# An LSTM recurrence with side work on TensorE: side products cut into quarters, and the first half of the rows mixed three steps earlier

### What is the reference?

```python
# stage 0, per tile of 16 time steps: a causal convolution, two projections, a scan, an output product
conv = conv_b + sum(x_pad[:, k:k + L, :] * conv_w[k, 0] for k in range(K))    # K = 16 taps
proj = conv @ Wp + bp;  u = x @ Ws + bs                                      # 512 -> 128, 512 -> 64
state = decay * state + dt * softplus(b) * u;  y = tanh(c) * state
x = x + (y @ Wo + bo)                                                        # 64 -> 512
# stage 1: the LSTM, 512 dependent steps, H = 512
xW = x @ Wx + b
a = xW[t] + prev_h @ Wh
i, f, o = sigmoid(a[:, :3 * H]) in three parts;  g = tanh(a[:, 3 * H:])
next_c = f * prev_c + i * g;  next_h = o * tanh(next_c)
x = x + h
# stage 2 reads rows that are mixed with those of the step before, sorted to experts
xk = x + (xprev - x) * time_maa_k
```

### What does the change do?

`project`, `packed_inputs` and `outputs` take one feature block at a call in place of two; `turn_rows` takes two of its four blocks at a call and waits for the mixing of each block by itself. The semaphores that others wait for are raised after the second block of a pair, and after the fourth of the rows. The step tuples are changed so that the side work of TensorE stands in all steps but 2 and 5. The scaling and mixing of the first half of the rows moves from steps 4 and 5 to steps 1 and 2, and five of the convolution's instructions of a tile change their steps. Nothing that is computed changes. The code ahead of the first tile calls the same functions block by block, in the same order; its part of the diff is left out.

```diff
--- before.py
+++ after.py
@@ -221,11 +221,11 @@
     x_dram = ins["xT"]
     LOT, ENDS = 8, 4
     CONVS = KD * TAPS
-    CONV_AT = [[0, 5, 10, 15, 18, 21, 24, 28, 32], [0, 5, 10, 13, 17, 20, 23, 27, 32]]
-    PROJECT_AT, INPUTS_AT, PROJECT_NEXT_AT, OUTPUTS_AT = 1, (7, 10), 9, (10, 11)
-    XS_HIGH_AT, XS_LOW_AT, U_LOW_AT = (4, 8), (5, 9), 11
+    CONV_AT = [[0, 5, 10, 13, 18, 22, 25, 29, 32], [0, 5, 10, 13, 17, 20, 23, 27, 32]]
+    PROJECT_AT, INPUTS_AT, PROJECT_NEXT_AT, OUTPUTS_AT = (0, 1), (6, 7, 10, 11), (8, 15), (9, 11, 12, 12)
+    XS_HIGH_AT, XS_LOW_AT, U_LOW_AT = (4, 8), (5, 9), 12
     SOFT_AT, SCAN_AT, BLOCK_AT, SPLIT_AT, KEEP_X2_AT = 2, 4, (11, 12), (12, 13), (7, 15)
-    SCALE_AT, MIX_AT, TURN_AT, ROWS_AT = (4, 9), (5, 10), (6, 13), (7, 14)
+    SCALE_AT, MIX_AT, TURN_AT, ROWS_AT = (1, 9), (2, 10), ((3, 4), (13, 14)), (5, 14)
     LOW_AT = (13, 14)
     LAST_SCALE_AT, LAST_MIX_AT, LAST_TURN_AT, LAST_ROWS_AT = (1, 4, 9), (2, 5, 10), (3, 6, 11), (4, 7, 12)
 
@@ -409,17 +409,18 @@
     def tensor(pe):
         mm = nc.tensor.matmul
 
-        def project(m, q):
-
+        def project(m, k):
+
+            q = k // 2
             if isinstance(m, int) and m == 1:
                 pe.wait_ge(s["conv1_ready"], 2 * (q + 1))
             else:
                 pe.wait_ge(s["conv_done"], CONVS * by_vector(m) + CONVS // 2 * (q + 1))
-            if q == 0 and later(m, 1):
+            if k == 0 and later(m, 1):
                 pe.wait_ge(s["soft_abs"], m)
-            for k in (2 * q, 2 * q + 1):
-                last = mm(proj_ps, wp[:, k, :], conv[:, k, :], start=k == 0, stop=k == KD - 1)
-            last.then_inc(s["proj_part"], 1)
+            last = mm(proj_ps, wp[:, k, :], conv[:, k, :], start=k == 0, stop=k == KD - 1)
+            if k % 2 == 1:
+                last.then_inc(s["proj_part"], 1)
 
         def inputs(m, q):
             second = isinstance(m, int) and m == 1
@@ -434,20 +435,21 @@
                           stop=k == KD - 1)
             last.then_inc(s["u_part"], 1)
 
-        def packed_inputs(n, four, q):
-            m = n + 3
+        def packed_inputs(n, four, k):
+            m, q = n + 3, k // 2
             high, low = xs_of(n, four)
-            pe.wait_ge(s["xs_ready"], 2 * n + q + 1)
-            if q == 0:
+            if k % 2 == 0:
+                pe.wait_ge(s["xs_ready"], 2 * n + q + 1)
+            if k == 0:
                 pe.wait_ge(s["ws_ready"], 1)
                 pe.wait_ge(s["drive_ready"], m)
-            for k in (2 * q, 2 * q + 1):
-                left = [(ws_pack[:, k, :], high[:, k - 2 * q, :], u_pair),
-                        (ws_pack[:, k, 0:N_STATE], low[:, k - 2 * q, :], u_ps)]
-                for i in (0, 1) if k < KD - 1 else (1, 0):
-                    last = mm(left[i][2], left[i][0], left[i][1], start=k == 0 and i == 0,
-                              stop=k == KD - 1 and i == 0, skip_group_check=True)
-            last.then_inc(s["u_part"], 1)
+            left = [(ws_pack[:, k, :], high[:, k - 2 * q, :], u_pair),
+                    (ws_pack[:, k, 0:N_STATE], low[:, k - 2 * q, :], u_ps)]
+            for i in (0, 1) if k < KD - 1 else (1, 0):
+                last = mm(left[i][2], left[i][0], left[i][1], start=k == 0 and i == 0,
+                          stop=k == KD - 1 and i == 0, skip_group_check=True)
+            if k % 2 == 1:
+                last.then_inc(s["u_part"], 1)
 
         def convolve1(k):
 
@@ -458,28 +460,30 @@
                           start=i == 0, stop=i == TAPS - 1)
             last.then_inc(s["conv1_summed"], 1)
 
-        def outputs(m, q):
+        def outputs(m, k):
+            q = k // 2
             pe.wait_ge(s["y_high_ready"], 2 * m + 2)
             pe.wait_ge(s["y_ready"], m + 1)
             if later(m, 1):
                 pe.wait_ge(s["x1_ready"], 2 * m - 1 + q)
-            if q == 1 and later(m, 3):
+            if k == 2 and later(m, 3):
                 pe.wait_ge(s["rows_ready"], 2 * (m - 3) + 1)
-            for k in (2 * q, 2 * q + 1):
-                part = out_ps[q][:, (k - 2 * q) * LTILE:(k - 2 * q + 1) * LTILE]
-                mm(part, wo_pair[:, k * P:(k + 1) * P], y_pair, start=True, stop=False)
-                last = mm(part, wo_rest[0:OUT_ROWS, k * P:(k + 1) * P], y_high[0:OUT_ROWS], start=False, stop=True)
-            last.then_inc(s["out_done"], 1)
-
-        def turn_rows(m, u):
+            part = out_ps[q][:, (k - 2 * q) * LTILE:(k - 2 * q + 1) * LTILE]
+            mm(part, wo_pair[:, k * P:(k + 1) * P], y_pair, start=True, stop=False)
+            last = mm(part, wo_rest[0:OUT_ROWS, k * P:(k + 1) * P], y_high[0:OUT_ROWS], start=False, stop=True)
+            if k % 2 == 1:
+                last.then_inc(s["out_done"], 1)
+
+        def turn_rows(m, u, blocks):
 
             r = 2 * m + u
-            if later(m, 1) or u:
+            if 0 in blocks and (later(m, 1) or u):
                 pe.wait_ge(s["rows_ready"], r)
-            pe.wait_ge(s["mixed"], KD * (r + 1))
-            for k in range(KD):
+            for k in blocks:
+                pe.wait_ge(s["mixed"], KD * r + k + 1)
                 last = nc.tensor.transpose(rows_ps[:, k * P:(k + 1) * P], mix[:, k, :], ident)
-            last.then_inc(s["rows_turned"], 1)
+            if KD - 1 in blocks:
+                last.then_inc(s["rows_turned"], 1)
 
         def input_products(m, par, q):
             if q == 0:
...
@@ -550,19 +558,28 @@
                 if n == 0 and st == 0:
                     for q in range(2):
                         inputs(2, q)
-                    project(2, 0)
-                if ahead >= 2 and st == PROJECT_AT:
-                    project(n + 2, 1)
-                for m, u in rows_work(n, st, TURN_AT, LAST_TURN_AT):
-                    if u == 1 and ahead >= 2:
-                        pe.wait_ge(s["x1_ready"], 2 * (n + 3))
-                    turn_rows(m, u)
+                    for k in (0, 1):
+                        project(2, k)
+                if ahead >= 2 and st in PROJECT_AT:
+                    project(n + 2, 2 + PROJECT_AT.index(st))
+                if n == NLT - 1:
+                    for m, u in rows_work(n, st, (), LAST_TURN_AT):
+                        turn_rows(m, u, range(KD))
+                elif later(n, 1):
+                    for u in range(2):
+                        if st not in TURN_AT[u]:
+                            continue
+                        if u == 1 and ahead >= 2 and st == TURN_AT[u][0]:
+                            pe.wait_ge(s["x1_ready"], 2 * (n + 3))
+                        half = TURN_AT[u].index(st)
+                        turn_rows(n - 1, u, (2 * half, 2 * half + 1))
                 if ahead >= 3 and st in INPUTS_AT:
                     packed_inputs(n, four, INPUTS_AT.index(st))
-                if ahead >= 2 and st in OUTPUTS_AT:
-                    outputs(n + 2, OUTPUTS_AT.index(st))
-                if ahead >= 3 and st == PROJECT_NEXT_AT:
-                    project(n + 3, 0)
+                for k in range(KD):
+                    if ahead >= 2 and st == OUTPUTS_AT[k]:
+                        outputs(n + 2, k)
+                if ahead >= 3 and st in PROJECT_NEXT_AT:
+                    project(n + 3, PROJECT_NEXT_AT.index(st))
                 if not (ahead == 0 and st == LSTEPS - 1):
                     pe.wait_ge(s["h_ready"][0], t + 2)
                     pe.wait_ge(s["turned"][1], t + 1)
```

More of the change, by code:

```diff
@@ L512, in tensor @@
         convolve1(0)
-        project(0, 0)
+        for k in (0, 1):
+            project(0, k)
         inputs(0, 0)
         convolve1(1)
-        project(0, 1)
+        for k in (2, 3):
+            project(0, k)
         inputs(0, 1)
@@ L519, in tensor @@
         pe.wait_ge(s["steps"], 7)
-        for q in range(2):
-            outputs(0, q)
-        project(1, 0)
+        for k in range(KD):
+            outputs(0, k)
+        for k in (0, 1):
+            project(1, k)
         for q in range(2):
@@ L525, in tensor @@
         convolve1(3)
-        project(1, 1)
+        for k in (2, 3):
+            project(1, k)
         pe.wait_ge(s["wx_ready"], KD)
@@ L530, in tensor @@
             input_products(0, 0, q)
-        for q in range(2):
-            outputs(1, q)
+        for k in range(KD):
+            outputs(1, k)
         for q in range(NBLK // 2, NBLK):
@@ L572, in tensor @@
         tiles(pe, tile)
-        turn_rows(NLT - 1, 1)
+        turn_rows(NLT - 1, 1, range(KD))
     def scalar(act):
```

### What did one profiled run look like?

How to read it: one execution, slowest core, us unless ns; L and a number is a source line. 1 busy time by engine, 2 the same in 40 slices (tenths; PEclk the granted TensorE clock), 3 DMA queues, 4 the chain that set the end, 5 groups by cost and what they waited for, 6 DMA issues and landing times.

```text
span 3987.0 us, 107353 instructions
## 1 busy us (share of the span) xinstructions
PE 3840.0 (96%) x44162; PEld 2549.1 (64%) x44162; DVE 3058.6 (77%) x9981; ACT 1752.3 (44%) x5452; POOL 289.2 (7%) x345
## 2 busy tenths in 40 slices
PE   7999999999999999999999999999969999999996
PEld 6666666666666666666666666666548888888543
DVE  8888888888888888888888888886555555555598
ACT  5344444444344444444444444443335445444475
POOL 1100000000000000000000000000000000000353
PEclk9999999999999999999999999999989999999998
DMA  3611111112111111112111111111125545545674
GB/s 134 202 28 28 28 36 28 28 33 38 31 28 28 29 35 28 33 31 37 29 28 28 36 28 28 33 25 18 55 80 178 186 172 186 199 177 193 219 272 150
DMA packets 421694, 317.33 MB, mean 80 GB/s; under 512 B 298217, under 2 KB 331497, under 8 KB 418132
## 3 DMA queue, kind: packets, MB, share of 16 engines
q1 hardware_dynamic: 399488, 234.57, 22.6%
q0 software_dynamic: 17696, 66.79, 4.3%
q10 hardware_dynamic: 4020, 9.10, 0.6%
HBM read 210.03 MB, written 100.70 MB: 78 GB/s over the span
## 4 chain that ended last, share of the span: by engine, by line
PE 80%; DVE 14%; ACT 4%; issue 1%; DMA 1%; POOL 0%; DVEq 0%; ACTq 0%; POOLq 0%; SPq 0%
PE bank L500 39%; PE bank L1024 12%; PE bank L1025 10%; PE bank L1026 10%; PE bank L1125 5%; DVE buf L760 3%; DVE buf L861 2%; DVE buf L878 1%; PE bank L421 1%; ACT buf L716 1%; DVE buf L883 1%; ACT L591 1%; ACT L713 1%; DVE buf L872 1%; DVE buf L875 1%
## 5 line engine op out<-in xcount | busy, mean ns | idle before, releaser
L500 PE MATMUL bank<-buf,buf 128*16 128x256 f32 x32768 | 1867.4, 380 | 64.2 <-DVE buf L883 61.7
L500 PEld LDWEIGHTS bank<-buf,buf 128*16 128x16 f32 x32768 | 905.0, 97 | 870.2 <-DVE buf L883 96.3
L1024 PE MATMUL bank<-buf,buf 128*128 128x256 f32 (+1 forms) x3072 | 1037.6, 338 | 2.7 <-DVE buf L1330 1.5
L1025 PE MATMUL bank<-buf,buf 128*128 128x256 f32 (+1 forms) x3072 | 980.2, 319 | 0.0
L1026 PE MATMUL bank<-buf,buf 128*128 128x256 f32 (+1 forms) x3072 | 979.7, 319 | 0.0
L760 DVE SCALAR_TENSOR_TENSOR buf<-buf,buf,buf 128x256 f32<-128x256 f32 x1860 | 842.5, 480 | 0.0
L861 DVE STREAM_TRANSPOSE buf<-bank 128x256 f32<-128x256 f32 x1024 | 459.3, 449 | 389.9 <-PE bank L500 351.8
L713 ACT ACTIVATE buf<-buf 128x96 f32<-128x96 f32 x1024 | 292.2, 285 | 1051.6 <-DVE buf L866 1051.2
L1024 PEld LDWEIGHTS bank<-buf,buf 128*128 128x128 f32 x3072 | 580.3, 189 | 254.8 <-issue 210.2
L1026 PEld LDWEIGHTS bank<-buf,buf 128*128 128x128 f32 x3072 | 582.1, 189 | 43.5
L1025 PEld LDWEIGHTS bank<-buf,buf 128*128 128x128 f32 x3072 | 582.8, 190 | 41.3
(11 more groups left out here) (155 smaller groups left out, 2974.5 us busy)
## 6 DMA issues: line engine op xcount, KB each, us to landing
buf<-in_wk SPq DMA_DIRECT2D x16, 2048.0 KB, 11.3
buf<-in_wv SPq DMA_DIRECT2D x16, 2048.0 KB, 9.1
buf<-x_scratch SPq DMA_DIRECT2D x32, 1024.0 KB, 7.7
buf<-in_xT SPq DMA_DIRECT2D x62, 496.0 KB, 3.7
buf<-in_xB SPq DMA_DIRECT2D x32, 512.0 KB, 3.6
expert_in_scratch<-buf POOLq DMA_DIRECT2D x16, 1024.0 KB, 21.4
x_scratch<-buf SPq DMA_DIRECT2D x32, 512.0 KB, 9.4
buf<-expert_in_scratch SPq DMA_DIRECT2D x16, 1024.0 KB, 12.7
```

The costliest lines, as they stand in the source:

```text
L500: last = mm(gate_ps[hf][32 * j:32 * j + B, 0:HCOLS], hist[:, k, at_step(slot_at)], wh[:, k, j * GCOLS + hf * HCOLS:j * GCOLS + (hf + 1) * ...
L1024: nc.tensor.matmul(out, left[0], right[0], start=first, stop=False)
L1025: nc.tensor.matmul(out, left[0], right[1], start=False, stop=False)
```

### What were the times without the change?

| | |
|---|---|
| time, median of 3 runs | 3988.05 us (3987.64 to 3988.18) |
| the profiled execution's time | 3988.76 us |
| its span | 3987.0 us |
| TensorE busy (PE) | 3840.0 us (96%) |
| VectorE busy (DVE) | 3058.6 us (77%) |
| ScalarE busy (ACT) | 1752.3 us (44%) |
| share of the chain that ended last | PE 80%, DVE 14%, ACT 4% |
| line 500 (`recur`) in that chain | 39% of the span |
| mean granted TensorE clock | 0.993 |
| the tile that was looked at (1529.60 to 1619.05 us) | 89.45 us |

### What did the forecast say?

TensorE was taken to set the recurrence's pace, with about 1.43 us idle per tile; winning 1.35 us in each of some 28 tiles saves 38 us, about 1%, giving 3950 us, between 3940 and 3970.

### What happened to the run time?

The kernel now needs 1.2% less time.

The changed kernel takes 3941.43 us (median of 4 runs, 3939.33 to 3942.31), the kernel before 3987.85 us (3987.29 to 3988.18): a ratio of 0.9882, with a 95% interval from 0.9870 to 0.9894, or 46.4 us less. The execution profiled after the change took 3939.33 us, with a span of 3937.5 us. TensorE's last recurrent product begins at 2891.6 us there, and began at 2940.5 us before: 48.9 of the 49.5 us between the two spans are won in the recurrence.

A forecast was written before the change was run, and what follows sets the result against it.

The forecast's parts named there:

- A step without side work has no slack, so side work costs its length there: Recurrence: a bare step takes 5.2 us, hidden state just in time; step 1's four projection instructions cost their whole 0.87 us.
- The idle time lies in steps 0, 4, 6 and 15: TensorE in a tile: hidden state late by 0.34 us in step 0, 0.48 in 4, 0.49 in 6, some in 15.
- Its size, about 1.43 us a tile, of which 1.35 would be won: TensorE's idle time: tile of 89.45 us less 88.02 busy; 1.35 us won in each of some 28 tiles, 38 us.
- In step 4 the table loads of ScalarE hold the gates back: Step 4: two ScalarE table loads, 1.28 us each, delay the gates; TensorE idle 0.48 us there.
- The mixing makes step 6 late, and VectorE has room for it at step 2: VectorE's 0.96 us mixing ending step 5 delays step 6; at step 2 it replaces two convolution instructions, with some room.
- The prediction's rival, VectorE too full in step 2: VectorE lacks room, mixing delays the next transpose, tiles wait about 1.8 us, not 1.4; near 4000 us; slower: chance 0.03.
- Half of the transposes each into steps 3 and 4, since they fit into idle time: Steps 3 and 4: half the transposes moved there would fit into TensorE's idle time; step 4 had 0.48 us.
- Half a projection each into steps 15 and 0, since it fits: Steps 15 and 0: half a projection, about 0.43 us each, would fit into idle time, 0.34 us in step 0.

The follow-up runs named there:

- undivided pieces: Kernel before with only its step tuples changed: mixing at step 2, side products whole but moved, such as both first projections in step 15; 3943.03 us.
- mixing late: Changed kernel with first rows' scaling and mixing back at steps 4 and 5, old convolution order, their transposes at steps 6 and 7; 3968.84 us.

### Why was the prediction right, and where a term was too small?

The forecast was 3950 us, between 3940 and 3970, from 1.35 us saved in each of 28 tiles. The kernel took 3941.43 us, 46.4 less than before.

**The main cause of the 46.4 us.** TensorE sets the pace of the recurrence, and before the change it stood idle in four of the sixteen steps of a tile, 1.68 us together, or 47 us over 28 tiles. The change puts side work of TensorE into three of these places and takes the lateness from the fourth; a tile takes 87.79 us in place of 89.43. The parts, each by a run: with only the mixing at step 2 the old kernel was 14.9 us faster; the changed kernel with its transposes of the first rows moved from steps 3 and 4 to step 6 was 13.0 us slower; with its projections back in pairs at steps 1 and 9 it was 13.1 us slower. Together 41.0 us. The remaining 5.4 us are no more than the intervals of these times leave open (5 to 7 us to either side). They fit the 0.19 us of step 15 (5.3 us over 28 tiles), which vanished in the run with the projections moved back while two transposes stood in step 14. No run took these out of step 14, so that share is argued from the step's length in that trace. The tiles' lengths in the traces give the same parts: of 1.70 us a tile, 0.61 go with the mixing, 0.44 with the transposes and 0.43 with the projections. As a cross-check, the change without the mixing's move and with the transposes at steps 6 and 7 lost 27.4 us, close to 14.9 plus 13.0.

**A step without side work has no slack, so side work costs its length there.** Right for the step by itself: outside the four late steps each took 5.20 us in both kernels, and step 8, bare before, took 5.64 us with a projection product of 0.43. It is too strict for a step just ahead of a late one: side work can be free there, as the points on the transposes and on the projections below show.

**The idle time lies in steps 0, 4, 6 and 15.** Right, and no other step showed any.

**Its size, about 1.43 us a tile, of which 1.35 would be won.** This is the term that was too small. It came from the span of a tile less TensorE's busy time. The lengths of the steps, less their side work and the bare 5.20, give 1.68 us; next to nothing is left of it after the change, and 1.64 were won where 1.35 had been reckoned (1.70 on average over 28 tiles). A matmul's busy time reaches beyond the start of what follows (in the timeline one of line 1024 is 0.28 us long, and the next starts 0.12 us behind it), so it can cover the beginning of a wait: 0.25 of the 1.68 us were hidden. With 1.64 us for each of the same 28 tiles the sum would have been 46 us and not 38. The Trainium skill, Perfetto Trace Analysis (the note at its head), calls matmul busy time a bad metric for how close a kernel is to roofline, because matmuls are pipelined; this trace agrees that it misleads, by those 0.25 us. The range of 3940 to 3970 us held the time only at its lower end for this reason.

**In step 4 the table loads of ScalarE hold the gates back.** Right, and shown: with the logarithm replaced by an exponential, so that nothing was loaded in the tiles, the step took 5.20 us and not 5.74, and the kernel before was 18.1 us faster (some 15 us of it by this step). The Trainium skill, ScalarE: Activation LUTs (What ACT_TABLE_LOAD costs), gives 1283 ns for a load, and the trace agrees with 1.28 us. It adds about 1380 ns of draining to every switch, and there the measurement decides otherwise: two loads and the logarithm between them took 3.03 us from 1549.61 to 1552.64 us, which leaves no such time.

**The mixing makes step 6 late, and VectorE has room for it at step 2.** Right. With the mixing alone moved, step 6 fell from 6.19 to 5.64 us, its bare length and its transposes, and step 2 kept its 5.20. The lateness was not 0.96 us but 1.03 at VectorE's transpose (4.00 us after the product, now 2.97), and only 0.55 of it reached TensorE. The prediction's rival, VectorE too full in step 2, did not come about: in the trace of the change VectorE still waits 0.23 us for TensorE after the mixing.

**Half of the transposes each into steps 3 and 4, since they fit into idle time.** They were free, but step 3 had no idle time (5.21 us). Step 4 waited for ScalarE's loads however late TensorE reached it, so what step 3 took longer, step 4 waited less: together 10.93 us with the transposes and 10.95 without. In step 6 of the changed kernel, which had no idle time left, the same four cost their full 0.44 us.

**Half a projection each into steps 15 and 0, since it fits.** The saving was right, the reason too narrow. A piece need not fit into the idle time of its step: 0.87 us of projection in step 15 alone, with step 0 left bare, did as much, because the late engine catches up while TensorE is busy: with it, the first transpose of the gates in step 0 began 2.85 us after its product and not 3.31. Steps 15 and 0 less their projections took 10.41 us so, and 10.42 with the halves. What counts is the sum over the late step and the steps just ahead of it. So the cut by feature block, which is most of the diff, is not what made the kernel faster: undivided pieces in good places took 3943.03 us.

### What carries over to other kernels?

When one engine sets the pace and a second one is late in a few steps of a cycle, measure every step from start to start, take off the bare length and the side work, and list the excess: the sum of that list is what rescheduling could win here. With 1.64 us a tile and 28.3 tiles, both taken from the measured change, it foretold the times of six variants of this kernel within 4 us. Move side work of the pacing engine into the late steps, and just ahead of them, and side work of the late engine out of the steps before. Do that with whole pieces first: here they came within 1.6 us of the cut ones.

### What did the runs show that was not expected?

Before the change step 15 was 0.19 us over its bare length, though VectorE was not late at its start. VectorE in the kernel before, the two transposes of the gates of step 15, after the product that began at 1520.80 us:

```profile
1523.66 0.45 DVE L861 STREAM_TRANSPOSE buf<-bank 128x256 f32<-128x256 f32 x1 [0.27 <-PE bank L500]
1524.14 0.29 DVE L866 SCALAR_TENSOR_TENSOR buf<-buf,buf 128x128 f32<-128x128 f32 x1
1524.82 0.45 DVE L861 STREAM_TRANSPOSE buf<-bank 128x256 f32<-128x256 f32 x1 [0.38 <-PE bank L500]
```

The second begins 4.02 us after the start of the product, and 3.72 after it in step 9 (1580.03 less 1576.31), with the first at 2.86 and 2.85. TensorE is not late: its next instruction starts 3.58 us after the product in both steps. Yet VectorE, which by the profile waits for TensorE, goes on 0.3 us later.

GpSimd issues a scatter of mixed rows (`DMA_INDIRECT`) in this very step. The row before, and the row after for the first half of the rows, whose scatter the change moved from step 8 to step 6:

```profile
1523.45 0.98 POOL L370 DMA_INDIRECT expert_in_scratch<-buf,buf  x1 [35.54 <-ACT buf L651]
```

```profile
1535.61 1.24 POOL L370 DMA_INDIRECT expert_in_scratch<-buf,buf  x1 [31.69 <-ACT buf L668]
```

They begin 2.65 us after the product of step 15 before, and 2.63 us after that of step 6 after the change (1532.98), where the second transpose is late too (3.98 us, 1536.96). The table gives medians over the tiles between 300 and 2700 us, in us after the product's start.

| kernel | step | scatter begins | second transpose begins |
|---|---|---|---|
| before | 15 | 2.65 | 4.03 |
| mixing alone moved; no table loads; undivided pieces | 15 | 2.64 | 3.99 |
| changed; projections in pairs; undivided pieces | 6 | 2.63 to 2.64 | 3.98 to 3.99 |
| changed; mixing late; projections in pairs; transposes in step 6 | 15 | 2.40 to 2.41 | 3.80 to 3.81 |
| transposes in step 6 | 8 | 2.40 | 3.80 to 3.81 |
| before; mixing alone moved; no table loads | 8 | 2.16 to 2.17 | 3.71 to 3.72 |
| mixing late, the rest as changed | 9 | 3.27 | 3.71 |

In steps without a scatter it begins at 3.71 or 3.72 us, unless VectorE's own work is late (steps 0 and 6). So the late transpose goes with a scatter that begins about 2.64 us into the step, and it moved with it to step 6. Two transposes in step 14 delay the product of step 15 by their 0.22 us but not the scatter, which then begins at 2.41 us, and step 15 takes its bare 5.20 us (seen in the kernel with paired projections; without them in step 14 it took 5.38 us with the mixing alone moved, and 5.38 without the table loads). Durations on GpSimd are rough, and no run left the scatter out or moved it alone, so that it is the cause is not shown.
